# A state-space scan with a fused mixture of experts: the order of GpSimd's two operations in a slot

### Which function is being tuned?

```python
dt = softplus(einsum('blr,dr->bld', dt, dt_proj_w) + dt_proj_b)
A = -exp(A_log)
def step(h, inputs):
    dt_t, B_t, C_t, u_t = inputs
    dA = exp(dt_t[:, :, None] * A)                               # decay
    h = dA * h + (dt_t * u_t)[:, :, None] * B_t[:, None, :]      # drive
    y = einsum('bdn,bn->bd', h, C_t)                             # product and sum
    return (h, y)
...
y = ys.transpose(1, 0, 2) + u * D
y = y * silu(z)                                                  # gate
return einsum('bld,ed->ble', y, out_proj_w)
```

### Which lines change?

GpSimd's loop calls the same two functions in another order: in slot m it makes its half of the drive of slot m+1 and then the product of the states of slot m-1, where it made the product first. The waits inside the two functions are as they were.

```diff
             drive(0)
             for m in range(NSLOT):
                 k, s = divmod(m, NQ)
+                drive(m + 1)
                 if m:
                     product(m - 1)
-                drive(m + 1)
             product(NSLOT - 1)
```

### What did one profiled run look like?

How to read it: one execution, slowest core, us unless ns; L and a number is a source line. 1 busy time by engine, 2 the same in 40 slices (tenths; PEclk the granted TensorE clock), 3 DMA queues, 4 the chain that set the end, 5 groups by cost and what they waited for, 6 DMA issues and landing times.

```text
span 579.8 us, 6224 instructions
## 1 busy us (share of the span) xinstructions
PE 435.9 (75%) x1612; PEld 180.1 (31%) x1612; DVE 510.9 (88%) x545; ACT 431.0 (74%) x696; POOL 491.5 (85%) x148
## 2 busy tenths in 40 slices
PE   5737687868786479586888787787868795867695
PEld 3513142423332214142333232323323241322242
DVE  3449899989999999898999999999999999989443
ACT  2646969778788396969888888888788979866410
POOL 0039999999999599999999999999999999999600
PEclk9878797979889698898999799979998999979699
DMA  6199492937475619192939494857566675931100
GB/s 221 54 242 250 115 218 66 210 101 156 109 147 132 133 39 214 53 216 71 221 111 212 115 206 106 197 133 169 147 155 155 150 174 127 209 106 50 36 27 37
DMA packets 36810, 81.02 MB, mean 140 GB/s; under 512 B 5216, under 2 KB 7152, under 8 KB 34600
## 3 DMA queue, kind: packets, MB, share of 16 engines
q1 hardware_dynamic: 36632, 80.28, 57.7%
q10 hardware_dynamic: 144, 0.36, 0.2%
HBM read 68.22 MB, written 12.40 MB: 139 GB/s over the span
## 4 chain that ended last, share of the span: by engine, by line
PE 22%; DVE 15%; POOL 15%; ACT 11%; issue 10%; DVEq 0%; ACTq 0%; POOLq 0%
POOL PR L1184 13%; DVE HS L1008 10%; PE YP L551 4%; ACT DA L753 3%; POOL DB L1197 3%; DVE DB L990 2%; PE WPZ L464 2%; PE BQ L522 2%; ACT L879 2%; PE WPU L483 2%; ACT L873 2%; PE WPD L447 2%; PE WPU L436 2%; PE DA L649 1%; DVE XT L1046 1%
## 5 line engine op out<-in xcount | busy, mean ns | idle before, releaser
L1184 POOL TENSOR_TENSOR PR<-HS,CREP 128x2048 f32<-128x2048 f32 x72 | 326.1, 4530 | 18.9 <-DVE HS L1008 18.6
L1008 DVE TENSOR_TENSOR_SCAN HS<-DA,CARRY,DB 128x512 f32<-128x512 f32 (+1 forms) x256 | 298.6, 1201 | 10.6 <-ACT DA L753 10.6
L753 ACT ACTIVATE DA<-DTREP,AN 128x512 f32<-128x512 f32 x288 | 195.3, 686 | 76.6 <-DVE HS L1008 74.1
L1197 POOL TENSOR_TENSOR DB<-DUREP,BS 128x1024 f32<-128x1024 f32 x72 | 170.7, 2371 | 36.6 <-DMA DUREP<-scr_du 35.4
L522 PE MATMUL BQ<-U,WB 128*128 128x512 f32 x144 | 88.4, 699 | 64.6 <-DVE DB L990 62.7
L551 PE MATMUL YP<-PR,PB 128*32 128x512 f32 x576 | 90.0, 679 | 33.0 <-POOL PR L1184 32.9
L990 DVE TENSOR_TENSOR DB<-DUREP,BQ 128x1024 f32<-128x1024 f32 x72 | 86.1, 1196 | 4.9 <-DMA DUREP<-scr_du 3.0
L1008 DVE TENSOR_TENSOR_SCAN HS<-DA,HINIT,DB 128x512 f32<-128x512 f32 (+1 forms) x64 | 62.6, 996 | 5.5 <-ACT DA L753 5.5
L522 PEld LDWEIGHTS BQ<-U,WB 128*128 128x128 f32 x144 | 25.7, 204 | 99.8 <-DVE DB L990 91.9
L741 ACT ACTIVATE BS<-BQ 128x512 f32<-128x512 f32 x72 | 42.0, 583 | 4.3 <-PE BQ L522 4.3
L483 PE MATMUL WPU<-XN,WU 128*128 128x256 f32 (+1 forms) x190 | 41.9, 370 | 2.7 <-DVE XN L918 2.7
(11 more groups left out here) (145 smaller groups left out, 471.6 us busy)
## 6 DMA issues: line engine op xcount, KB each, us to landing
DUREP<-scr_du SPq DMA_DIRECT2D x68, 256.0 KB, 4.6
DTREP<-scr_dt SPq DMA_DIRECT2D x68, 256.0 KB, 7.5
CREP<-scr_c SPq DMA_DIRECT2D x68, 256.0 KB, 10.5
scr_du<-DU SPq DMA_DIRECT2D x18, 256.0 KB, 2.0
scr_dt<-DTS SPq DMA_DIRECT2D x18, 256.0 KB, 2.0
GU<-in_gate_up SPq DMA_DIRECT2D x8, 512.0 KB, 10.2
X<-in_x SPq DMA_DIRECT2D x4, 576.0 KB, 6.3
DN<-in_down SPq DMA_DIRECT2D x8, 256.0 KB, 8.0
```

The costliest lines, as they stand in the source:

```text
L753: nc.scalar.activation(DA[:, n % RING_A, :], DTREP[k % 2][:, r, :], ACT.Exp, scale=AN[:, 4 * q + r:4 * q + r + 1]).then_inc(s_da, 1)
L1008: ins = nc.vector.tensor_tensor_scan(H[m % 2][:, r, cols], DA[:, n % RING_A, cols], DB[m % 2][:, r, cols], start[:, at:at + 1], ALU.mult, ...
L1184: nc.gpsimd.tensor_tensor(PR[m % 2][:], H[m % 2][:], CREP[k % 2][:, q, :].unsqueeze(1).to_broadcast([P, NR, T]), ALU.mult).then_inc(s_prod, 1)
L1197: nc.gpsimd.tensor_tensor(DB[m % 2][:, 2:4, :], DUREP[k % 2][:, 2:4, :], BS[m % 2][:].unsqueeze(1).to_broadcast([P, 2, T]), ALU.mult).then ...
```

### How fast was the old version?

| | before |
|---|---|
| median of three runs | 577.17 us |
| profiled execution, its own time | 581.63 us |
| its span | 579.8 us |
| VectorE busy | 510.9 us (88%) |
| GpSimd busy | 491.5 us (85%) |
| TensorE matmul busy | 435.9 us (75%) |
| ScalarE busy | 431.0 us (74%) |
| chain that ended last, by engine | PE 22%; DVE 15%; POOL 15%; ACT 11% |

### What happened to the run time?

The edit cost 7.5% of the run time.

The changed kernel takes 622.20 us, the median of four runs (621.08 to 625.51), against 577.87 us of the kernel before on the same chip: a ratio of 1.075 over the runs, with a 95% interval of 1.0702 to 1.0799 (the two medians alone give 1.077). The profiled execution spans 621.4 us where it spanned 579.8 us, 41.6 us more.

The account below looks back on a forecast made before the run. The prediction took GpSimd and VectorE to bound the loop together. Losses at the gate and the first scan two slots on, together about 1 us in each of 17 chunks, took 577 to 594 us; it named 593 us, range 578 to 607.

Parts of the forecast that it names:

- GpSimd and VectorE bound the loop together: Whole slot loop: GpSimd's product, 4.53 us, and drive, 2.37 us, make about 6.9 us of a slot of about 7.1 us.
- Nothing waits for the earlier drive: GpSimd's drive goes 4.5 us earlier without gain; the scan's idle time is put down to ScalarE's decays.
- The product ends 2.4 us later: GpSimd's product behind the drive: the gate, once per chunk of four slots, waits for it, after TensorE's sums.
- 1.5 to 2.3 us in some chunks: VectorE's gate: product ends near 328.4, not 326.08, so the gate moves from 328.19 to 329.7 to 330.5.
- 0.5 us where expert work comes ahead of the gate: Chunks where VectorE adds expert output first: the gate comes later anyway, so only 0.5 us is lost.
- about 1 us in each of 17 chunks: Losses at the gate and the first scan two slots on, taken together: 17 us.
- Only the gate and the first scan two slots on wait for the product: The two waiters named for GpSimd's later product: the gate once per chunk, and VectorE's first scan two slots later.
- The first scan two slots on costs 0.4 us a chunk: VectorE's scan may start 6.9 us, not 4.5 us, after the scan freeing the product; part hides in ScalarE's 0.77 us wait.
- The slack of 2.3 us: VectorE's slack over GpSimd, its shortest slots taking 5.9 us; its loss leaves uneven slots no longer evened out.
- The strongest way to another end: GpSimd's 6.9 us per slot sets the pace, VectorE's later start replaces idle time: near 579 us; within 2% had chance 0.35.

### Why was the prediction wrong?

The main cause: in the new order GpSimd's product stands behind a drive that waits for the same scans as the product, so every product ends one drive (2.36 us) later after its scans, and this delay is not a one-time shift but sits in loops that close once a chunk. A kernel with the new order kept, the drive's wait moved one slot back by a third drive buffer, and ScalarE's copy of B put earlier in one slot of four, took 598.03 us; with the copy moved and without that buffer it took 625.46 us, with 579.54 us for the kernel before: 27.4 of 45.9 us hang on this release. The remaining 18.5 us are not isolated and their cause stays open. There GpSimd's drive waits 30.9 us for ScalarE's copy of B, and VectorE still waits 20.0 us ahead of its gates. With that copy made one decay earlier in every slot the kernel took 605.97 us: ScalarE then stood waiting for the copy's input, and GpSimd's wait for the copy rose from 28.1 to 38.6 us.

Point by point:

- *GpSimd and VectorE bound the loop together, with 6.9 us of GpSimd's work in a slot of 7.1 us.* Right; start to start a pair of drive and product is 6.80 us, 27.2 us a chunk.
- *Nothing waits for the earlier drive.* Right: no idle time of a scan was ended by GpSimd's drive before, and making it first gave nothing back.
- *The product ends 2.4 us later, and the gate, once a chunk, is the first to wait for it.* Right in mechanism: VectorE's idle time ahead of the 18 gates went from 4.0 to 28.5 us, and making only the gate's product wait behind the drive, one slot of four, took 617.36 us, against 622.20 us with all four.
- *This costs 1.5 to 2.3 us in some chunks and 0.5 us where expert work comes ahead of the gate; with 0.4 us more it is about 1 us in each of 17 chunks, 17 us.* This step failed, in its sum and in its sizes. The sum doesn't follow from its own terms: in the kernel before VectorE adds expert output ahead of 5 of the gates, so 12 chunks at 1.9 us (the middle of its range) and 5 at 0.5 us make 25 us, and with 0.4 us a chunk 32 us, which is 602 to 609 us and not 594. (The 593 us that it named is 1 us under its sum besides.) The terms were too small as well. Gate to gate a chunk went from 28.42 to 30.63 us, 2.21 us more in the mean, 37.6 us over 17 chunks, and 4.0 us ahead of the first gate were not in the sum at all. In ten chunks of the expert part, the stretches that end at a gate with expert output ahead of it grew by 1.5 us in the mean, from 28.44 to 29.94 us, and the others by 3.2 us, from 27.25 to 30.49 us. The step laid a later gate on the old timeline and let VectorE's other work hide part of the delay. But the gate holds the scans of the second slot, these release GpSimd's next pair, and three pairs later comes the next gate: in one chunk 20.4 us of GpSimd, 2.1 us to the gate, then the gate and the second slot's scans, 29.91 us in all. A loop of that kind hides nothing unless it has slack against the engine that sets the pace, and it had none to speak of: less one drive (2.33 us start to start) this one would be 27.6 us long, an estimate from this one chunk, against the 27.2 us of GpSimd's own four pairs.
- *Only the gate and the first scan two slots on wait for the product.* Incomplete. With the gate's product first again, so that VectorE waited there no more than 1.7 us, the kernel still took 605.65 us. The product's sum stands in TensorE's order ahead of the u projection and of a variance, and ScalarE's table loads, the decays and the fourth slot's scans follow from these: a second loop with one drive more than before. It was 29.56 us long in a chunk in which the u projection ran slowly (4.11 us, at a granted clock of 0.57), and 28.93 us in a later one in which it took 2.32 us at 1.00. Putting that sum behind the projections brought 605.65 to 597.07 us; the same move in the kernel with the full change and a later gate brought nothing (614.88 and 619.34 us).
- *The first scan two slots on costs 0.4 us a chunk.* Too much: with a third buffer for the states, which takes that wait away, the kernel took 625.13 us, no better than the 622.20 us with it. The slack of 2.3 us that was to be lost there doesn't follow from the figures given for it either: 5.9 less 4.5 us is 1.4 us. The wait is not nothing in every order: with the gate put 2.4 us later in VectorE's order the scans waited 14.3 us for products, and the kernel took 614.88 us.
- *The strongest way to another end: GpSimd's pace of 6.9 us per slot hides it all, 579 us.* It did not: GpSimd's idle time grew by 41.3 us, nearly all of the 41.6 us by which the span of the profiled execution grew (579.8 to 621.4 us).

That a late product holds up projections which don't use it is an effect of TensorE's order: in the kernel with the gate's product first, TensorE waited 1.92 us for a product, summed it from 138.18 to 139.24 us, and began the u projection as that ended, at 139.18 us. The Trainium skill states the order behind this (PSUM — Partial Sum Buffer, Engine vs sequencer instructions): matmuls start and complete in program order, and the queues of the other three engines are first in, first out. The trace agrees in that stretch: the u projection began only as the sum ended.

One other cause can be excluded from the rows: that the new order makes GpSimd and VectorE get in each other's way. The product took 4521 ns after and 4530 ns before, the scan 1202 and 1201 ns. The Trainium skill has a rule by which they could (SBUF — State Buffer, SBUF: two separate sides): a GpSimd operation that reads SBUF and a VectorE operation with two SBUF inputs exclude each other. Of the scan's two large inputs only the drive lies in SBUF, the decays come from PSUM, and no row here shows a lengthening of that kind between the two orders.

### What carries over to other kernels?

When two operations of one engine wait for the same event, the second pays for the first; put first the one that more depends on, and count for it not only the direct readers but everything behind them in each engine's order. Then look for the loop: follow the delayed result round until it comes back to the same engine, and if that loop is about as long as the engine's own work in a period, the whole delay is paid in every period. Cutting one of several loops of nearly equal length gave little here, so look for what they have in common, here the drive's release.

### What did the runs show of the hardware that was not expected?

TensorE's sum of a product took 1.06 us in one slot and 1.93 us in the next: at 126.60 to 127.80 us of the kernel after the granted clock was 1.00 (2.4 GHz), at 133.50 to 135.40 us, the sum ahead of the gate, it was 0.50 (1.2 GHz). Ahead of both TensorE had stood idle, for 2.23 and 2.45 us, but only the second followed a stretch with a lower clock already (0.57 at 129.20 to 131.10 us). A slow sum ahead of a gate, 124.40 to 126.40 us at 0.50, is also found in the kernel before. The mean granted clock went from 0.906 to 0.873; the 0.87 us lie in the loop through the gate where it happens, so part of a chunk's loss can be a slower TensorE that waits more. How much can be bounded for this one place: over the 18 gates the sum ahead of them took 25.4 us before and 28.6 us after, so 3.2 us of the 41.6 us. Nor does a lower clock go with every loss: with the drive first in all but the first slot of a chunk, the mean granted clock was 0.904 and the kernel took 605.65 us. No run isolates what the clock costs in all.
